# Bundled transposes, quarters and swapped copies by DMA, and more folds on VectorE and GpSimd in a pairwise-interaction tower

## What was changed

- Couples are transposed in bundles: two couples of a 256-wide stage, or two or four of a 128-wide one, fill the bank `tps` and are copied out by one instruction. New tables (`BUNDLES`, `SUMS_AT`) place the bundles and the sums; the sums come after steps that stand just ahead of bundles in many places.
- In all stages but the first, `quarters` is filled by eight DMAs a group from `xs`, and `special` in all stages by four DMAs each, all of them issued from SyncE's queue, which also loads the weights.
- `prod` holds 40 blocks of 512 columns (28 before), `rows` and `xs` 32 (24), `quarters` 4 (3); `xs`, `quarters` and `special` are cut to 256 columns.
- Folds on VectorE: 9, 3, 7, 17 and 0 steps in the five stages (before 0, 0, 6, 9 and 5). GpSimd folds 28 steps of the last stage (before 8).
- The ids of the first stage are loaded ahead of the rest.

```diff
-RING = 28 * COLS
+RING = 40 * COLS
-ROWS_RING = 24
-XS_RING = 24
-Q_RING = 3
+ROWS_RING = 32
+XS_RING = 32
+Q_RING = 4
-STAGES = ((0, 128, 8, 4), (128, 128, 8, 4), (256, 256, 4, 3), (512, 256, 4, 3), (768, 256, 4, 3))
+STAGES = ((0, 128), (128, 128), (256, 256), (512, 256), (768, 256))
+BUNDLES = (
+    ((0, 0, 2), (0, 2, 2), (1, 4, 2), (4, 6, 2), (7, 8, 2), (10, 10, 2), (15, 12, 2), (22, 14, 2)),
+    ((-3, 0, 4), (0, 4, 4), (3, 8, 4), (11, 12, 4)),
+    ((-14, 0, 2), (-4, 2, 2), (-2, 4, 2), (0, 6, 2), (4, 8, 2), (7, 10, 2), (12, 12, 2), (19, 14, 2)),
+    ((-9, 0, 2), (-6, 2, 2), (-3, 4, 2), (-1, 6, 2), (3, 8, 2), (9, 10, 2), (15, 12, 2), (19, 14, 2)),
+    ((-9, 0, 2), (-7, 2, 2), (-6, 4, 2), (0, 6, 2), (1, 8, 2), (7, 10, 2), (10, 12, 2), (16, 14, 2)),
+)
+SUMS_AT = (
+    ((20, 14), (25, 20), (32, 30), (38, 31)),
+    ((12, 9), (23, 22), (30, 30), (31, 31)),
+    ((4, 3), (6, 6), (8, 7), (10, 10), (12, 11), (16, 15), (18, 16), (20, 19), (23, 21), (26, 24), (29, 26),
+     (31, 29), (33, 31)),
...
-FIRST_AT = (0, 0, 0, 0, 1, 1, 3, 4, 6, 7, 9, 11, 14, 16, 19, 22)
-NEXT_AT = (-8, -6, -5, -4, -2, -1, 1, 3, 5, 6, 8, 9, 12, 14, 18, 21)
-SWAPPED_AT = {3: 2, 16: 13, 30: 27}
+SWAPPED_AT = {6: 2, 22: 18, 30: 27}
+QUARTERS_EARLY = 6
-FOLDED = ((), (), (5, 9, 13, 19, 23, 27), (5, 8, 11, 14, 17, 19, 21, 24, 27), (5, 9, 13, 21, 25))
+FOLDS_AT = (
+    {1: (0,), 2: (2,), 4: (4,), 7: (7,), 10: (9,), 21: (19,), 25: (24,), 27: (27,), 30: (29,)},
+    {3: (2,), 12: (10,), 14: (13,)},
+    {3: (1,), 16: (15, 16), 19: (18,), 23: (21,), 25: (23,), 29: (28,)},
+    {1: (0,), 3: (3,), 4: (2,), 5: (4, 5), 7: (7,), 10: (9,), 12: (12,), 14: (14,), 17: (15,), 18: (16, 17),
+     19: (18,), 21: (20,), 25: (23, 25), 28: (28,)},
+    {},
+)
-POOL_FOLDED = (12, 14, 17, 18, 20, 22, 24, 26)
+POOL_FOLDED = (
+    0, 1, 2, 3, 4, 5, 7, 8, 9, 10, 11, 12, 13, 14, 15, 16, 17, 18, 19, 20, 21, 23, 24, 25, 26, 27, 28, 29
+)
...
         @block.sync
...
+            def load_quarters(s, g):
+                if s == 0:
+
+                    return
+                number, cols = (GROUPS - 1) * s + g - 1, STAGES[s][1]
+                sp.wait_ge(x_ready, bundles_with(s, 2 * g + 1))
+                if number >= Q_RING:
+
+                    past, of = divmod(number - Q_RING, GROUPS - 1)
+                    sp.wait_ge(drained, units_before(past, steps_of_group(of + 1)[-1] + 1))
+                for n in range(PARTNERS):
+                    slot, f = x_slot(s, 2 * g + n // 2), n % 2
+                    for part in range(2):
+                        of = EMBED * f + PART * part
+                        sp.dma_start(quarters[PART * n:PART * (n + 1), number % Q_RING, part, 0:cols],
+                                     xs[of:of + PART, slot, 0:cols]).then_inc(quarters_loaded[number % Q_RING], 16)
...
+            sp.dma_start(idx[:, 0:2 * COUPLES], ids[:, 0:2 * COUPLES]).then_inc(first_ids_loaded, 16)
...
+            for s in range(len(STAGES)):
+                for k in range(STEPS):
+                    for t, g in quarters_at(s, k):
+                        load_quarters(t, g)
+                    for plain, at in SWAPPED_AT.items():
+                        if at == k:
+                            load_specials(s, plain)
+                    now = STEPS * s + k
+                    for b in range(W_FIRST if now == 0 else now + W_RING - 1, now + W_RING):
+                        if b < STEPS * len(STAGES):
+                            load_weights(b)
...
         @block.scalar
...
+            def copy_bundle(b):
+                _, s, first, couples = ALL_BUNDLES[b]
+                cols, slot = STAGES[s][1], x_slot(s, first)
+                act.wait_ge(transposed, b + 1)
...
+                of = tps[:, 0:couples * cols].rearrange("p (n c) -> p n c", c=cols)
+                nc.scalar.activation(xs[:, slot:slot + couples, 0:cols], of, ACT.Copy).then_inc(x_ready, 1)
...
         @block.vector
...
+            def fold(s, k):
+
+                dve.wait_ge(drained, units_before(s, k + 1))
                 cols = STAGES[s][1]
...
+                for f in range(2):
+                    both = products_at(s, k, QUAD * f, QUAD).rearrange("p (t h c) -> p t h c", h=2, c=cols)
+                    nc.vector.tensor_tensor(both[:, :, 0, :], both[:, :, 0, :], both[:, :, 1, :], ALU.add
+                                            ).then_inc(folded, 1)
...
         @block.tensor
...
-            def transpose_couple(s, j, groups):
-                first, chunks = first_chunk(s, j), STAGES[s][1] // P
+            def transpose_bundle(b, groups):
+                _, s, first, couples = ALL_BUNDLES[b]
+                start, chunks = first_chunk(s, first), couples * STAGES[s][1] // P
                 pe.wait_ge(consts_loaded, 3 * 16)
-                pe.wait_ge(gathered[s][j], 16 * 2 * chunks)
-                bank_is_free(COUPLES * s + j, groups)
+                pe.wait_ge(gathered[b], 16 * 2 * chunks)
+                bank_is_free(b, groups)
                 for c in range(chunks):
-                    done = nc.tensor.transpose(tps[:, c * P:(c + 1) * P], rows[:, (first + c) % ROWS_RING, :],
+                    done = nc.tensor.transpose(tps[:, c * P:(c + 1) * P], rows[:, (start + c) % ROWS_RING, :],
                                                ident[:])
                 done.then_inc(transposed, 1)
```

More of the change, by code:

```diff
@@ L84, in is_fold, with steps_of_group @@
     return STEPS_OF[k][0][2][0] == "fold"
-def last_of_group(g):
-    return max(k for k in range(STEPS) if STEPS_OF[k][0][2][:2] == ("fold", g))
+def steps_of_group(g):
+    return [k for k in range(STEPS) if STEPS_OF[k][0][2][:2] == ("fold", g)]
 def specials_of(k):
@@ L113, in prod_places @@
     at, found, starts = 0, {}, []
-    for s, (_, cols, _, _) in enumerate(STAGES):
+    for s, (_, cols) in enumerate(STAGES):
         size = 2 * STEP * cols
@@ L125, with sums_after, bundles_at, bundles_with @@
 PROD_AT = prod_places()
[L128 to L137, removed]
-    return found
[L141 to L147, removed]
+def sums_after(s, k):
+    found = []
+    for t, plan in enumerate(SUMS_AT):
+        done = 0
+        for after, left in plan:
+            if STEPS * t + after == STEPS * s + k:
+                found += [(t, n) for n in range(done, left)]
+            done = left
+    return found
+ALL_BUNDLES = [(STEPS * s + at, s, j, n) for s, of in enumerate(BUNDLES) for at, j, n in of]
+def bundles_at(s, k):
+    return [b for b, (at, _, _, _) in enumerate(ALL_BUNDLES) if at == STEPS * s + k]
+def bundles_with(s, j):
+    return [t == s and first <= j < first + n for _, t, first, n in ALL_BUNDLES].index(True) + 1
+def quarters_at(s, k):
+    return [(t, g) for t in range(len(STAGES)) for g in range(1, GROUPS)
+            if max(ALL_BUNDLES[bundles_with(t, 2 * g) - 1][0],
+                   STEPS * t + steps_of_group(g)[0] - QUARTERS_EARLY) == STEPS * s + k]
 def first_chunk(s, j):
@@ L161, in x_slot @@
     return (COUPLES * s + j) % XS_RING
[L164 to L169, removed]
 def folds_before(s, k):
-    return sum(len(folds_of(t, n)) for t in range(s + 1) for n in range(STEPS if t < s else k))
+    return 2 * (sum(len(FOLDED[t]) for t in range(s)) + sum(n < k for n in FOLDED[s]))
 def build(nc, out, ids, tables, wtiles, wtop1, btop1, wtop2, btop2, wtop3, dense_rows, eye, ones, ones4):
@@ L191, in build @@
         rows = sb("rows", [P, ROWS_RING, 2 * EMBED])
-        xs = sb("xs", [P, XS_RING, COLS])
-        quarters = sb("quarters", [P, Q_RING, 2, COLS])
-        special = sb("special", [P, SPECIALS, 2, COLS])
+        xs = sb("xs", [P, XS_RING, WIDE])
+        quarters = sb("quarters", [P, Q_RING, 2, WIDE])
+        special = sb("special", [P, SPECIALS, 2, WIDE])
         weights = sb("weights", [P, W_RING, STEP * P])
@@ L221, in build @@
         mlp_loaded = sem("mlp_loaded")
-        gathered = [[sem(f"gathered{s}_{j}") for j in range(COUPLES)] for s in range(len(STAGES))]
+        gathered = [sem(f"gathered{b}") for b in range(len(ALL_BUNDLES))]
         weights_loaded = [sem(f"weights_loaded{s}") for s in range(W_RING)]
@@ L225, in build @@
         x_ready = sem("x_ready")
-        quarters_ready = sem("quarters_ready")
-        special_ready = sem("special_ready")
+        quarters_loaded = [sem(f"quarters_loaded{n}") for n in range(Q_RING)]
+        quarters_copied = sem("quarters_copied")
+        special_loaded = sem("special_loaded")
         products = sem("products")
@@ L255, in _, with load_weights @@
         def _(sp):
-            sp.dma_start(idx[:], ids).then_inc(ids_loaded, 16)
-            for b in range(len(STAGES) * STEPS):
+            def load_weights(b):
                 if b >= W_RING:
@@ new lines, in load_specials @@
+            def load_specials(s, k):
+                cols = STAGES[s][1]
+                sp.wait_ge(x_ready, bundles_with(s, 2 * max(specials_of(k)) + 1))
+                before = [n for n in SWAPPED_AT if n < k]
+                if before:
```

(137 more changed lines are left out.)

28 lines of the change are left out of this document (10 added, 18 removed), and 3 rows, old and new, of the table SUMS_AT.

## What the kernel has to compute

```python
e = jnp.stack([tbl_0[ids[:, 0]], ..., tbl_31[ids[:, 31]]], axis=1)   # (1024, 32, 64)
pw = jnp.einsum('bpi,pij->bpj', e[:, ids_x, :], w)                   # w: (496, 64, 64)
z = jnp.einsum('bpj,bpj->bp', pw, e[:, ids_y, :])                    # (1024, 496)
h = jnp.concatenate([z, dense_ctx], axis=1)
h = jnp.maximum(h @ W_top1 + b_top1, 0.0)                            # 512 wide
h = jnp.maximum(h @ W_top2 + b_top2, 0.0)                            # 256 wide
y = h @ W_top3
```

## Where the time went without the edit

| | before |
|---|---|
| time, median of 3 runs | 453.84 us |
| the profiled execution, its own time | 454.33 us |
| its span | 452.5 us |
| TensorE matmul (PE) busy | 419.7 us (93%) |
| VectorE (DVE) busy | 314.7 us (70%) |
| ScalarE (ACT) busy | 191.3 us (42%) |
| GpSimd (POOL) busy | 266.4 us (59%) |
| granted TensorE clock | 1.00 |
| the chain that ended last | PE 79%, ACT 9%, issue 6%, DVE 2%, POOL 2%, DMA 1% |
| in that chain, ACT's copies to `quarters` | 4% |

### One profiled run, no edit

The page is one execution under the profiler, slowest core; times in us unless marked ns, Lnnn a source line. Parts: engine busy times, 40 slices in busy tenths (PEclk is TensorE's granted clock), DMA queues, the critical chain, the costliest instruction groups (busy, mean ns, idle before and its releaser), DMA issues.

```text
span 452.5 us, 11970 instructions
## 1 busy us (share of the span) xinstructions
PE 419.7 (93%) x4968; PEld 295.4 (65%) x4968; DVE 314.7 (70%) x329; ACT 191.3 (42%) x550; POOL 266.4 (59%) x268
## 2 busy tenths in 40 slices
PE   0579899999999999999999999999989999999997
PEld 0468778888777776666665665655657667676442
DVE  0177586776579899877785875747888889899400
ACT  1575356653576353106472362221457337113022
POOL 5777777777777777777777777765730004444000
PEclk9999999999999999999999999999999999999999
DMA  7276565666774444434443433323433233320000
GB/s 225 51 217 185 171 205 172 173 181 181 232 218 121 115 125 120 113 102 106 105 127 75 117 95 75 95 53 87 114 109 94 74 92 95 100 88 1 1 1 0
DMA packets 32010, 52.17 MB, mean 115 GB/s; under 512 B 7379, under 2 KB 7635, under 8 KB 31829
## 3 DMA queue, kind: packets, MB, share of 16 engines
q1 hardware_dynamic: 23764, 43.01, 30.8%
q0 software_dynamic: 8192, 8.40, 10.1%
HBM read 51.38 MB, written 0.00 MB: 114 GB/s over the span
## 4 chain that ended last, share of the span: by engine, by line
PE 79%; ACT 9%; issue 6%; DVE 2%; POOL 2%; DMA 1%; DVEq 0%
PE pbuf L490 42%; PE zacc L517 22%; PE tps L472 5%; ACT quarters L320 4%; PE tps L524 3%; PE pbuf L524 3%; POOL rows L289 2%; DVE prod L405 2%; PE tps L530 2%; PE pbuf L530 2%; PE tps L536 1%; DMA rows<-tbl_d,idx 1%; ACT special L344 1%; ACT special L342 1%; ACT special L345 1%
## 5 line engine op out<-in xcount | busy, mean ns | idle before, releaser
L405 DVE TENSOR_TENSOR prod<-pbuf,quarters 128x1024 f32<-128x1024 f32 x224 | 262.4, 1218 | 97.0 <-PE pbuf L490 94.0
L289 POOL DMA_INDIRECT rows<-tbl_d,idx x256 | 247.4, 966 | 85.5 <-issue 75.6
L490 PE MATMUL pbuf<-xs,weights 64*128 64x256 f32 (+1 forms) x2480 | 251.6, 348 | 2.5 <-DVE prod L405 1.9
L490 PEld LDWEIGHTS pbuf<-xs,weights 64*128 64x128 f32 x2480 | 197.4, 189 | 47.3 <-issue 24.6
L517 PE MATMUL zacc<-prod,window 128*32 128x256 f32 (+1 forms) x2256 | 102.9, 334 | 0.6 <-issue 0.6
L320 ACT ACTIVATE quarters<-tps 32x256 f32<-32x256 f32 (+1 forms) x280 | 92.4, 330 | 3.3
L517 PEld LDWEIGHTS zacc<-prod,window 128*32 128x32 f32 x2256 | 65.5, 110 | 33.9 <-issue 6.3
L307 ACT ACTIVATE xs<-tps 128x256 f32<-128x256 f32 (+1 forms) x80 | 27.3, 341 | 129.1 <-PE tps L472 118.4
L296 POOL TENSOR_TENSOR prod<-prod 128x1024 f32<-128x1024 f32 x8 | 18.9, 2363 | 65.1 <-DVE prod L405 65.1
L472 PE MATMUL tps<-ident,rows 128*128 128x128 f32 x128 | 31.7, 309 | 26.7 <-DMA rows<-tbl_d,idx 15.0
L472 PEld LDWEIGHTS tps<-ident,rows 128*128 128x128 f32 x128 | 14.4, 142 | 47.1 <-issue 44.7
(11 more groups left out here) (22 smaller groups left out, 89.8 us busy)
## 6 DMA issues: line engine op xcount, KB each, us to landing
weights<-wtiles_d SPq DMA_DIRECT2D x155, 256.0 KB, 2.8
rows<-tbl_d,idx POOLq DMA_INDIRECT x256, 2.9
wt<-wtop_d SPq DMA_DIRECT2D x1, 1024.0 KB
dense<-dense_d SPq DMA_DIRECT2D x1, 512.0 KB
wt<-wtop_d SPq DMA_DIRECT2D x1, 512.0 KB
idx<-ids_d SPq DMA_DIRECT2D x1, 128.0 KB, 2.1
ident<-eye_d SPq DMA_DIRECT2D x1, 64.0 KB, 2.3
y_d<-h1s SPq DMA_DIRECT2D x2, 2.0 KB
```

The lines of the kernel that those rows point to most:

```text
L289: pool.indirect_dma_start(rows[:, c % ROWS_RING, f * EMBED:(f + 1) * EMBED], None, tables[2 * j + f], bass.IndirectOffsetOnAxis(ap=idx[:, ...
L405: done = nc.vector.tensor_tensor(to, of, q, ALU.mult)
L490: done = nc.tensor.matmul(to[:, n, :], weights[a:a + EMBED, b % W_RING, duo * P:(duo + 1) * P], xs[a:a + EMBED, x_slot(s, i // 2), 0:cols] ...
```

## Expected

TensorE was taken to bound the kernel: 453.8 us less 13.6 for folds, 3 for bundled transposes and 5 of idle time gives 432 us, range 424 to 443; faster by over 0.2% had a chance of 0.93.

## Timing with the edit

The kernel now needs 5.4% more time.

The changed kernel takes 480.18 us (median of four runs, 475.94 to 486.16), the kernel before 454.18 us in the same comparison. The ratio is 1.0538, with a 95% interval of 1.0465 to 1.0611: it is 5.4% slower. The execution whose profile follows took 486.16 us; as the slowest of the four it is left out of the ratio, and its differences are some 6 us larger than those of the medians.

The account below looks back on a forecast made before the run.

Parts of the forecast that it names:

- TensorE bounds the kernel, and what counts is the work taken off it: Whole kernel: TensorE is busy 419.7 of 452.5 us at full clock, so work taken off it counts, then its idle time.
- 5 us of TensorE's idle time come back: Between the first 17 us and the tail: of some 17 us idle, partly behind ScalarE's quarter copies, 5 us come back.
- The way to the other side: Eight small DMAs a group queue with the weights; 0.7 us stall for each of 35 groups and bundles: 456 us; slower 0.05.
- 13.6 us for the folds: TensorE's sums: 24 more folded steps in wide stages take off 10.8 us, 12 in narrow ones 2.8, nearly all on path.
- the 2.8 us of it: Narrow stages: 12 new folded steps at 0.23 us each take 2.8 us off TensorE.
- 3 us for bundled transposes: TensorE's 128 transposes, 31.7 us: in 36 bundles, not 80 single couples, 3 us less work and changes of kind.
- GpSimd's 28 folds take 66 us and fit into the last stage: Last stage: 28 x 2.36 = 66 us on GpSimd, in about 80 us; a microsecond allowed near the final sums.
- nearly nine tenths: Fourth stage: VectorE makes 17 folded steps, two adds of 0.69 us each, and is busy for nearly nine tenths of it.
- The clock, which the prediction took as full: Whole kernel: TensorE's 419.7 us busy were read at a full granted clock; no term for a slower one.

## Afterwards

### Why the prediction was wrong

The prediction was 432 us, faster; the kernel took 480.18 us, slower by 5.4%. The main cause is the time that SyncE needs to issue 384 small copies, 0.59 to 0.60 us each whatever their size, in the queue that also feeds TensorE its weights. With all of them put back on ScalarE, and everything else as changed, the kernel took 440.23 us; with half the bytes in each of as many copies it took 477.98 us; with the copies left to SyncE and the weights issued by ScalarE it took 466.64 us.

- **TensorE bounds the kernel, and what counts is the work taken off it.** Right of the kernel before, and no longer true of the one after. The narrow second stage (128 columns) has 88 copies and 31 loads of weights; at 0.6 us a copy and at least 0.33 us a load that is 63 us of issue for a stage that took 54.35 us before. The stage now takes 89.30 us, in which SyncE's queue waits for only 8.6 us, where it waited for 39.3 us of the 54.35. With the copies of this stage alone back on ScalarE it takes 52.5 us and the kernel 449.44 us, so 30.7 of the 40 us between the changed kernel and the one with all copies on ScalarE arise there. The Trainium skill's "Perfetto Trace Analysis", section "What "DMA-bound" means", names this case: one kind of DMA-bound kernel has the issuing engine's row full of DMA slices, which are the generation of descriptors and not the movement of data. The trace agrees: twelve copies fill SyncE for 7.54 us, while the DMA engines are 52% busy over the stage, less than the 71% before.
- **5 us of TensorE's idle time come back, as the quarters' copies leave ScalarE.** This is the step that failed. The copies were moved from an engine that was 42% busy to a queue whose issue time the page doesn't count as busy, and the sum held no term for that time, which is 230 us in all. TensorE's idle time went from 32.8 to 64.7 us. With the copies on ScalarE it is 36.0 us, so nothing of the 5 us was to be had even there. The trace before had a bound to work from: its weights cost SyncE 328 ns of issue each. By that, 384 copies would have been 126 us, to be set against the 338 us for which that queue stood waiting. It would have shown the narrow stage filling up (119 issues, 39 of 54 us), though not that a copy costs nearly twice as much as a load of weights.
- **The way to the other side: quarters late and weights held up in one queue, 456 us, 1 in 20.** The mechanism was the right one, the size and the chance were not. It was priced at an assumed stall of 0.7 us for a group or bundle, when eight copies alone take 5 us of issue.
- **13.6 us for the folds.** The sums took 102.9 us before, 95.6 us after, and 94.1 us with the copies on ScalarE: 7.3 and 8.8 us less. With the copies on ScalarE and the folds of the kernel before they took 107.0 us, which makes 12.9 us for the folds in one order of work. The term was sized well for the sums themselves, but a part went again: with those folds the same 2256 matmuls take 4.1 us more in the new order than in the old. The granted clock was lower there (0.974, against 1.00) and the batches are 41 and not 32; which of the two counts isn't shown. And the 2.8 us of it that stood for the 12 folds in the narrow stages were not on the path: the first two stages end at 128.7 us with these folds and without. TensorE is idle for 22.6 of the first 74.6 us even with these folds and the copies on ScalarE.
- **3 us for bundled transposes.** Too little: they take 23.1 us, not 31.7, so 8.6 us less.
- **GpSimd's 28 folds take 66 us and fit into the last stage.** Right: 65.6 us, in a stage of 84.1 us, and 79.4 us with the copies on ScalarE, against the 80 forecast. VectorE is busy for 84% of the fourth stage, and 89% with the copies on ScalarE, as forecast (nearly nine tenths).
- **The clock, which the prediction took as full.** TensorE's busy time is 419.7 us before and after, though there is less to do. With the copies on ScalarE it is 401.7 us for the same 4680 instructions: 18 us are the slower clock. In the second stage of the changed kernel TensorE waited for most of 82 to 88.6 us and of 100 to 112 us, and from 88.6 to 124 us the granted clock is 0.59 to 0.70, where stretches at 1.2 GHz lie beside some at 2.4:

```profile
82.00:88.60 6.60, 1.21 (x17) 1.00 (x16) 0.40 (x1) 0.60 (x1) 4.93 (x6) 0.93 0.48 131
88.60:100.00 11.40, 8.87 (x96) 8.26 (x96) 6.51 (x7) 0.00 (x0) 8.65 (x10) 0.59 0.43 108
100.00:112.00 12.00, 4.02 (x39) 3.40 (x36) 5.60 (x9) 0.00 (x0) 9.04 (x10) 0.70 0.47 121
112.00:124.00 12.00, 10.31 (x167) 8.91 (x169) 3.84 (x5) 0.87 (x2) 9.17 (x10) 0.59 0.65 197
```

  In spans, the 46.7 us between the two profiled executions are 28.7 us more idle time and 18.0 us more busy time. (Some 6 us of the 46.7 are the excess of this execution over the median.) The idle time comes of the queue, and the busy time of the idle time, for the stretch from 112 to 124 us still runs slowly though TensorE has work again. The clock is a second price of the same cause.

With the copies on ScalarE, 440.23 us are still 8 us above the forecast. The third stage, which was to shrink, takes 95.7 us against 90.6 before. It holds 1012 of TensorE's instructions and not 986, and in it TensorE waits 5.67 us in one piece for ScalarE to empty the bank of the sums, behind copies of quarters. That wait belongs to the experiment as much as to the change; what the third stage would take with neither wasn't tried. Nor is it shown why a copy between places in SBUF costs SyncE 0.59 us and a load of weights 0.33 us.

### What to carry to other kernels

Before copies are moved to DMA, count the DMAs, multiply by the issue time of one on that queue, and set it against the length of the shortest stage that has its full share of them: the profile's busy times leave issuing out, so an engine that looks free may be full. What shows it is the queue's own waiting: it fell from 39.3 us of the narrow stage to 8.6. The issue time has to be that of such a copy, for a load of weights, at 0.33 us, gave too low a bound here. Small copies were dear by their number and not by their bytes, and in one queue with the weights they also delayed the weights behind them. The stall was paid twice, once as idle time and once at the lower clock behind it.

### What the runs showed of the hardware

An add on VectorE with both inputs in SBUF didn't run beside an add on GpSimd. In the run with all copies on ScalarE and the folds of the kernel before, both fold in the last stage. VectorE's two adds, usually 684 ns each, took 3.44 us together in the three places where they met one of GpSimd's, and that one took 2.73 us where it takes 2.36 alone:

```profile
386.81 3.44 DVE L468 TENSOR_TENSOR prod<-prod 128x512 f32<-128x512 f32 x2
386.98 2.73 POOL L336 TENSOR_TENSOR prod<-prod 128x1024 f32<-128x1024 f32 x1 [2.71 <-DVE prod L445]
```

```profile
L468 DVE TENSOR_TENSOR prod<-prod x40: 675/684/2842, 157.4 to 425.1; 128x512 f32<-128x512 f32 x40
```

The longest add took 2842 ns. VectorE's multiplications, with one input in PSUM, stay at 1.21 to 1.23 us beside GpSimd's folds. The Trainium skill's "SBUF — State Buffer", section "Who interferes with whom", says that a VectorE instruction with two inputs in SBUF contends with a GpSimd one that reads SBUF, calls the port pair that they share an exclusive lock, and says that the order of issue decides who blocks. The trace agrees: GpSimd's add, which began 0.17 us after VectorE's first, took 0.37 us longer than alone, and VectorE's second add waited until it was done. This speaks for the change's split, with VectorE's folds in the first four stages and GpSimd's in the last.
